# Attention scores from fp32r parts in 64-row tiles, with a ring of three wide PSUM buffers

### What does this kernel compute?

```python
B, S, HID, NH, HD = 2, 2048, 256, 16, 16
q, k = proj(wq, bq), proj(wk, bk)            # float32, b h s d
q = q * cos + rotate_half(q) * sin
k = k * cos + rotate_half(k) * sin
scores = einsum('bhqd,bhkd->bhqk', q, k) / sqrt(HD)
attn = softmax(scores, axis=-1)
x = layernorm(x + (attn @ v) @ wo.T + bo)
topw, sel = top_k(x @ Wg, 3)                 # cw: softmax weights of the chosen experts
h = gelu(einsum('bsd,edh->ebsh', x, Wup) + bup)
y = einsum('ebsh,ehd->ebsd', h, Wdown) + bdown
x = layernorm(x + einsum('bse,ebsd->bsd', cw, y))
```

### Which lines change?

Scores no longer come from bf16 parts. GpSimd writes a rounded fp32r copy of each value and the remainder, in three blocks of 16 rows; with the two rows for the maximum an operand has 50 rows, and two heads lie in one operand, at rows 0 and 64. Each matmul of scores covers one head's 50 rows and 512 columns; two of them fill a 1024-column PSUM buffer, in the first pass as in the second. There are three such buffers, which both passes use in turn. An exponential now covers two heads (128x1024), a row maximum two heads of 512 keys each. The product with V comes in two halves of 256 queries. The turned operands and the maximum's rows, which VectorE and ScalarE stored, are now both stored by ScalarE. The loop over groups, which was a hardware loop, is unrolled. Places of the diff are left out where only an old line goes; the old functions stand above.

```diff
-VW = 20
-SPLIT = 6 * HD
-ROWS = SPLIT + 2
+VW = 18
+HALF_Q = QC // 2
+PPG = HPG // 2
+HROWS = 64
+BLOCK1, BLOCK2, MAXROW, BLOCK3 = 0, HD, 2 * HD, 2 * HD + 2
+USED = BLOCK3 + HD
+KQ = S // 512
...
-    kq = sb("kq", [P, 2, 2, HPG, S], bf16)
-    identf, identb = sb("identf", [P, P]), sb("identb", [P, P], bf16)
-    aug = sb("aug", [P, 2, 2, TPB, SPLIT], bf16)
-    rem = sb("rem", [P, TPB, HD])
+    kq_raw = sb("kq_raw", [P, 2 * 2 * PPG * S])
+    kq = nc.alloc_sbuf_tensor_at("kq", [P, 2, 2, PPG, S], f32r, offset=kq_at)
+    identf = sb("identf", [P, P])
+    aug = sb("aug", [P, 2, 2, TPB // 2, P])
     vw = sb("vw", [P, 2, TPB, HPG, VW])
     probs = sb("probs", [P, 2, HPG, QC])
     part = sb("part", [P, QC])
-    mpart = sb("mpart", [P, HPG, NQ, S // SW])
-    nmax = sb("nmax", [P, NQ])
-    nm = sb("nm", [P, 2, NQ, 2], bf16)
+    mpart = sb("mpart", [P, 2, NQ, KQ, 2])
+    nmax = sb("nmax", [P, NQ, 2])
+    nm = sb("nm", [P, 2, NQ, 2, 2])
...
+    bdn_sb = carve(free, 2, D)
...
-    wide = [nc.alloc_psum_tensor(f"wide{i}", [P, SW], f32) for i in range(2)]
-    banks = [wide[i // 2][:, (i % 2) * 512:(i % 2 + 1) * 512] for i in range(4)]
-    banks += [nc.alloc_psum_tensor(f"bank{i}", [P, 512], f32) for i in range(4, 8)]
+    wide = [nc.alloc_psum_tensor(f"wide{i}", [P, SW], f32) for i in range(3)]
+    banks = [wide[i // 2][:, (i % 2) * 512:(i % 2 + 1) * 512] for i in range(6)]
+    banks += [nc.alloc_psum_tensor(f"bank{i}", [P, 512], f32) for i in range(6, 8)]
...
-    NK = S // SW
-    N_S = HPG * TPB * NK
-    N_T = HPG * 2 * 2
-    N_M = HPG * NQC
+    N_S = NQC * PPG * NQ * KQ
+    N_T = PPG * 2 * 4
+    N_M = NQC * PPG
     N_STEP = NQC * TPB
+    LEAD = PPG * NQ * KQ + 6
+    T_STEPS = 40
...
+    def ring_of_max(n):
+        return (n if n < LEAD else 2 * n - LEAD + 1) % 3
+    def ring_of_scores(m):
+        return (LEAD + m + min(m, NG * N_S - LEAD)) % 3
+    def place(n):
+        g, n = divmod(n, N_S)
+        qc, n = divmod(n, PPG * NQ * KQ)
+        pair, n = divmod(n, NQ * KQ)
+        return g, qc, pair, n // KQ, n % KQ
+    def max_due(m):
+        n = LEAD + m
+        return n if n < NG * N_S else None
+    def rows_due(n):
+        n -= 3
+        return [n // (NQ * KQ)] if 0 <= n < NG * N_S and n % (NQ * KQ) == NQ * KQ - 1 else []
+    def turns_due(g, step, pair):
+        k = 2 * step + pair
+        return [N_T * (g + 1) + u for u in range(N_T) if u * 2 * T_STEPS // N_T == k and g + 1 < NG]
...
+                for pair in range(PPG):
+                    if pair == 1:
+                        if g >= 2:
                             pool.wait_ge(s_pv, N_STEP * (g - 1))
                         nc.gpsimd.tensor_copy(vw[:, slot, :, :, 0:HD],
                                               v_all[:, g].rearrange("p t (h d) -> p t h d", d=HD)).then_inc(s_vw, 1)
...
                     for o in range(2):
...
+                        for half in range(2):
+                            k = (PPG * g + pair) * 4 + 2 * o + half
+                            if k >= 4:
+                                pool.wait_ge(s_T, 2 * k + 2 - 8)
+                            tiles = slice(half * (TPB // 2), (half + 1) * (TPB // 2))
+                            src = qk[:, g, tiles, o * GW + pair * 2 * HD:o * GW + (pair + 1) * 2 * HD].rearrange("p t (h d) -> p t h d", h=2)
+                            whole = aug[:, o, half].rearrange("p t (h c) -> p t h c", h=2)
+                            def col(b):
+                                return whole[:, :, :, b:b + HD]
+                            again, rest = (BLOCK2, BLOCK3) if o == 0 else (BLOCK3, BLOCK2)
+                            nc.gpsimd.tensor_copy(col(BLOCK1).bitcast(f32r), src).then_inc(s_high, 1)
+                            nc.gpsimd.tensor_copy(col(again).bitcast(f32r), src).then_inc(s_aug, 1)
+                            pool.wait_ge(s_high, k + 1)
+                            nc.gpsimd.tensor_tensor(col(rest), src, col(BLOCK1), ALU.subtract).then_inc(s_aug, 1)
...
+            misc, ring = Latest(), [Latest() for _ in range(3)]
+            def turn_parts(k):
+                g, u = divmod(k, N_T)
+                pair, o, c = u // 8, u // 4 % 2, u % 4
+                misc.clear()
+                pe.wait_ge(s_aug, 2 * (k // 2 + 1))
+                for t in range(4):
+                    last = nc.tensor.transpose(banks[7][:, t * P:(t + 1) * P], aug[:, o, c // 2, c % 2 * 4 + t, :], identf[:, :])
+                last.then_inc(s_T, 1)
+                misc.last = (s_Tev, k + 1)
+            def max_scores(n):
+                g, qc, pair, t, quarter = place(n)
+                if qc == 0 and t == 0 and quarter == 0:
+                    pe.wait_ge(s_Tev, N_T * g + 8 * (pair + 1))
+                buffer = ring_of_max(n)
+                ring[buffer].clear()
+                t = qc * NQ + t
+                for hh in range(2):
+                    at_ = slice(HROWS * hh, HROWS * hh + USED)
+                    last = nc.tensor.matmul(wide[buffer][:, hh * 512:(hh + 1) * 512], kq[at_, g % 2, 0, pair, t * P:(t + 1) * P],
+                                            kq[at_, g % 2, 1, pair, quarter * 512:(quarter + 1) * 512], start=True, stop=True)
+                last.then_inc(s_S, 1)
+                ring[buffer].last = (s_Sred, n + 1)
+            def max_rows(m):
+                misc.clear()
+                pe.wait_ge(s_nm, m + 1)
+                for t in range(NQ):
+                    for hh in range(2):
+                        row = HROWS * hh + MAXROW
+                        last = nc.tensor.matmul(banks[7][row:row + 2, t * P:(t + 1) * P], nm[:, m % 2, t, hh, :], identf[:, :],
+                                                start=True, stop=True, tile_position=(0, row))
+                last.then_inc(s_M, 1)
+                misc.last = (s_Mev, 2 * (m + 1))
+            def scores(g, step, pair):
                 qc, kt = step // TPB, step % TPB
...
+                m = PPG * (N_STEP * g + step) + pair
                 if kt == 0:
...
+                    pe.wait_ge(s_Mev, 2 * (N_M * g + PPG * qc + pair + 1))
+                buffer = ring_of_scores(m)
+                ring[buffer].clear()
+                for hh in range(2):
+                    at_ = slice(HROWS * hh, HROWS * hh + USED)
+                    last = nc.tensor.matmul(wide[buffer][:, hh * 512:(hh + 1) * 512], kq[at_, g % 2, 1, pair, kt * P:(kt + 1) * P],
+                                            kq[at_, g % 2, 0, pair, qc * QC:(qc + 1) * QC], start=True, stop=True)
+                last.then_inc(s_ST, 1)
+                ring[buffer].last = (s_exp, m + 1)
+            def pv(n, half):
+                g, step = divmod(n, N_STEP)
                 qc, kt = step // TPB, step % TPB
...
+                if half == 0:
+                    if step == 0:
+                        pe.wait_ge(s_vw, g + 1)
+                    if kt == 0 and (g or qc):
+                        pe.wait_ge(s_pve, NQC * g + qc)
+                    pe.wait_ge(s_exp, PPG * (n + 1))
+                part_q = slice(half * HALF_Q, (half + 1) * HALF_Q)
                 for h in range(HPG):
...
+                    last = nc.tensor.matmul(banks[6][32 * h:32 * h + VW, part_q], vw[:, g % 2, kt, h, :], probs[:, n % 2, h, part_q],
+                                            start=(kt == 0 and half == 0), stop=(kt == TPB - 1), tile_position=(0, 32 * h),
+                                            skip_group_check=True)
+                if half == 1:
+                    last.then_inc(s_pv, 1)
+            def outputs(k):
                 misc.clear()
...
+                pe.wait_ge(s_pve, k + 1)
                 for t in range(QC // P):
                     last = nc.tensor.transpose(banks[7][:, t * P:(t + 1) * P], part[:, t * P:(t + 1) * P], identf[:, :])
                 last.then_inc(s_O, 1)
...
+                misc.last = (s_Oev, k + 1)
+            for k in range(N_T // 2):
+                turn_parts(k)
+            for n in range(LEAD):
+                max_scores(n)
+                if n % 2 == 0 and n < N_T:
+                    turn_parts(N_T // 2 + n // 2)
+                for m in rows_due(n):
+                    max_rows(m)
+            for g in range(NG):
                 for step in range(N_STEP):
...
+                    n = N_STEP * g + step
+                    for pair in range(PPG):
+                        scores(g, step, pair)
+                        if n:
+                            pv(n - 1, pair)
+                        i = max_due(PPG * n + pair)
+                        if i is not None:
+                            max_scores(i)
+                        for m in rows_due(LEAD + PPG * n + pair):
+                            max_rows(m)
+                        for k in turns_due(g, step, pair):
+                            turn_parts(k)
+                    if n % TPB == 3 and n > TPB:
+                        outputs(n // TPB - 1)
+            for half in range(2):
```

(168 more changed lines are left out.)

93 lines of the change are left out of this document (9 added, 84 removed).

### Where does the old version spend its time?

The page is one execution under the profiler, slowest core; times in us unless marked ns, Lnnn a source line. Parts: engine busy times, 40 slices in busy tenths (PEclk is TensorE's granted clock), DMA queues, the critical chain, the costliest instruction groups (busy, mean ns, idle before and its releaser), DMA issues.

```text
span 2857.2 us, 52625 instructions
## 1 busy us (share of the span) xinstructions
PE 2597.7 (91%) x16512; PEld 1362.0 (48%) x16512; DVE 2243.2 (79%) x3753; ACT 1880.4 (66%) x3495; POOL 569.8 (20%) x796
## 2 busy tenths in 40 slices
PE   7789999999999999999999999978379999999993
PEld 3323223223223223223322222227279999999993
DVE  8898778778878878778778787707568998888885
ACT  0027777767777767777777677763168888888882
POOL 0332202202202202202203100015722222222222
PEclk9879999999999999999999999996589999999997
DMA  1000000000000000000001000003545464554434
GB/s 65 15 1 1 1 1 1 1 2 1 1 1 1 1 2 1 1 1 1 1 19 42 1 1 1 1 5 107 178 140 144 114 171 117 139 149 115 115 55 136
DMA packets 85336, 132.25 MB, mean 46 GB/s; under 512 B 15648, under 2 KB 74400, under 8 KB 79008
## 3 DMA queue, kind: packets, MB, share of 16 engines
q1 hardware_dynamic: 63264, 101.21, 11.2%
q0 software_dynamic: 21888, 28.72, 5.4%
HBM read 164.52 MB, written 40.87 MB: 72 GB/s over the span
## 4 chain that ended last, share of the span: by engine, by line
PE 80%; DVE 8%; issue 4%; ACT 3%; POOL 3%; DMA 1%; ACTq 0%; SPq 0%; POOLq 0%; DVEq 0%
PE bank L584 19%; PE bank L596 18%; PE wide L554 14%; PE bank L716 12%; PE wide L735 6%; PE bank L735 6%; POOL slots L477 3%; PE bank L541 2%; ACT probs L787 2%; DVE mpart L931 1%; PE bank L562 1%; PE wide L701 1%; DVE qk L909 1%; DVE kq L906 1%; DVE kq L903 1%
## 5 line engine op out<-in xcount | busy, mean ns | idle before, releaser
L787 ACT ACTIVATE probs<-bank 128x512 f32<-128x512 f32 x2048 | 1166.2, 596 | 452.2 <-PE bank L584 420.4
L931 DVE TENSOR_REDUCE mpart<-wide 128x1 f32<-128x1024 f32 x1024 | 1222.7, 1219 | 302.3 <-PE wide L554 299.1
L584 PE MATMUL bank<-kq 98*128 98x512 bf16 x2048 | 780.7, 386 | 45.6 <-ACT probs L787 16.6
L554 PE MATMUL wide<-kq 96*128 96x512 bf16 x2048 | 625.8, 388 | 18.8 <-DVE mpart L931 10.0
L584 PEld LDWEIGHTS bank<-kq 98*128 98x128 bf16 x2048 | 195.1, 96 | 887.2 <-ACT probs L787 740.1
L596 PE MATMUL bank<-probs,vw 128*20 128x512 f32 x4096 | 541.1, 600 | 8.1 <-ACT probs L787 5.8
L716 PE MATMUL bank<-w_r,h_r 128*128 128x256 f32 x2880 | 384.3, 283 | 1.2 <-DVE kq L1141 1.2
L716 PEld LDWEIGHTS bank<-w_r,h_r 128*128 128x128 f32 x2880 | 362.6, 192 | 1.4 <-DVE kq L1141 1.4
L488 POOL DMA_INDIRECT acc<-kq,dest x120 | 194.0, 1617 | 547.3 <-DVE kq L1141 506.7
L554 PEld LDWEIGHTS wide<-kq 96*128 96x128 bf16 x2048 | 193.0, 99 | 130.3 <-DVE mpart L931 24.2
L735 PE MATMUL wide<-x_r,w_r 128*128 128x256 f32 x1440 | 209.2, 289 | 6.4 <-DVE w_r L1093 4.9
(11 more groups left out here) (148 smaller groups left out, 2257.4 us busy)
## 6 DMA issues: line engine op xcount, KB each, us to landing
v_all<-w_exp SPq DMA_DIRECT2D x120, 1024.0 KB
kq<-slots SPq DMA_DIRECT2D x60, 264.0 KB, 3.1
bdn_sb<-b_exp SPq DMA_DIRECT2D x60, 128.0 KB, 2.1
kq<-x_t SPq DMA_DIRECT2D x8, 512.0 KB, 3.6
v_all<-x SPq DMA_DIRECT2D x4, 1024.0 KB, 9.8
acc<-kq SPq DMA_DIRECT2D x4, 1024.0 KB, 4.7
v_all<-acc SPq DMA_DIRECT2D x4, 1024.0 KB, 9.9
out<-v_all SPq DMA_DIRECT2D x4, 1024.0 KB, 4.5
```

Source lines behind the costliest of these rows:

```text
L554: last = nc.tensor.matmul(wide[i % 2][:, c * 512:(c + 1) * 512], kq[0:SPLIT, slot, 0, h, t * P:(t + 1) * P], kq[0:SPLIT, slot, 1, h, half ...
L584: nc.tensor.matmul(banks[4 + h % 2][:, :], kq[0:ROWS, slot, 1, h, kt * P:(kt + 1) * P], kq[0:ROWS, slot, 0, h, qc * QC:(qc + 1) * QC], sta ...
L787: nc.scalar.activation(probs[:, step % 2, h, :], banks[4 + h % 2][:, :], ACT.Exp, scale=float(1.0 / np.sqrt(HD))).then_inc(s_exp, 1)
L931: nc.vector.tensor_reduce(mpart[:, h, i // NK, i % NK:i % NK + 1], wide[i % 2][:, :], X, ALU.max).then_inc(s_Sred, 1)
```

### How fast was the old version?

| | before |
|---|---|
| time, median of 3 | 2863.57 us (2860.51 to 2864.18) |
| span of the profiled execution | 2857.2 us |
| TensorE matmul busy | 2597.7 us (91%) |
| VectorE busy | 2243.2 us (79%) |
| ScalarE busy | 1880.4 us (66%) |
| GpSimd busy | 569.8 us (20%) |
| exponentials | 2048 of 128x512 |
| row maxima of the first pass | 1024 of 128x1024 |

### What happened to the run time?

New time over old: 0.9665, so faster.

The new kernel takes 2765.43 us (2762.95 to 2770.39) against 2862.34 us, a ratio of 0.9665 [0.9653, 0.9677]: faster by 97 us, where 282 us were forecast, and inside the range.

The account below looks back on a forecast made before the run. No engine's instructions filled a step of 3.40 us; ScalarE and VectorE mostly waited for in-order TensorE. With VectorE then setting the pace at 2.8 us, 512 x 0.6 = 307 us less, 285 kept, gave 2580 us, range 2480 to 2790.

Parts of the forecast that it names:

- the price of a step: Attention's 512 steps: each falls from 3.40 us to 2.8 us, 512 x 0.6 = 307 us less in all.
- the term of 22 us: Attention: allowance for unequal steps and fetches of unrolled code, which lowers the gain of 307 us to 285 us.
- ScalarE's added stores: ScalarE in attention: the stores it gains give about 0.15 us a step back.
- The plain step, 2.8 us forecast: Attention after the change: VectorE sets the pace with about 2.5 us, and handovers bring the step to 2.8 us.
- the ring's hand-overs: PSUM buffer ring in attention: handovers between the three engines add to VectorE's 2.5 us, making 2.8 us a step.
- about 0.8 us off: TensorE in attention: two heads' matmuls overlap in row tiles, taking about 0.8 us from its 3.26 us a step.
- The side forecast: Score matmuls on TensorE: if row tiles do not overlap, the kernel takes about 2800 us.
- fp32r costs no more a column than bf16: Matmuls on TensorE: fp32r costs no more a column than bf16 seems to, 256 columns in 133 ns.
- ScalarE, 2.38 to 2.04 us: Exponentials on ScalarE: 1024 columns should take 1.02 us, so a step has 2.04 us for 2.38.
- The slower end: TensorE's clock falls towards half, score and V matmuls double, a step takes 3.6 us, time 2965 us; slower given 0.10.
- the condition: TensorE in attention: gaps let its clock, 0.99 before, fall towards half, giving 3.6 us a step.

### Why was the prediction right in direction and wrong in size?

**The main cause.** The kernel got 97 us faster (2765.4 us, ratio 0.9665) because the score matmuls of two heads lie side by side in 64-row tiles: with both reading all rows, so that they follow one another, it took 2996.5 us, 231 us more and 4.7% over the kernel before (that kernel computes the attention of the two heads' summed scores). Two things ate most of that gain. A chain of hand-overs sets the plain step at 2.81 us: with only the first-pass matmuls moved ahead of the V product the kernel took 2652.7 us, 113 us less. The forecast had room for this one, with 2.8 us. And the steps that are longer than plain, most of them with small work in them or just ahead, add 208 us; for these the forecast had 22 us.

**The step that failed: the price of a step.** The forecast took 3.40 us a step before, a mean over all steps, and set it against 2.8 us after, built up from plain steps alone: 0.6 x 512 = 307 us, less 22 us for unequal steps and fetches of unrolled code (no run shows what such fetches take). Like against like, the plain step went from 3.04 to 2.81 us, 0.23 x 512 = 118 us, and the mean from 3.36 to 3.22 us. Above 511 plain steps attention spent 167 us before and 208 us after. So the term of 22 us was mis-sized by 186 us, about the whole miss (282 us forecast, 97 measured). The forecast priced ScalarE's added stores, 0.15 us a step, but not the small matmuls that stand in TensorE's line.

**Where the rest went.** Attention's 1720.5 us became 1644.3 us. Plain steps gave 118 us. The steps across two groups gave 32 us more, which the forecast did not have: the old kernel emptied its queues at each group, 6.4 us for a step, and at the two turns of its hardware loop 11.3 and 11.5 us; in the new one it is 3.16 us. This is read from the two traces; unrolling was not tried by itself. The other unequal steps took 75 us back. By kinds, always above the kernel's own plain step: the steps with the maximum's rows had 73 us and have 96; those with turned operands and no rows 50 and 72; those with outputs alone 0 and 9; those with no small work 7 and 27, many of these right behind a step that has some. Of the 75 us some 10 are the clock: the first seven steps took 33.5 us at the lower level, and the same seven of the next six groups 23.2 us each.

A step with the maximum's rows takes 4.11 us, 1.3 over a plain one. Half of that is the float32 form of its matmuls, which hold TensorE 0.97 us; made of bf16 numbers they hold it 0.32 us, the step takes 3.45 us and the kernel 24 us less. The stores' place on ScalarE is not the cause: with them moved behind the next exponential the kernel was 16 us slower and not faster, and that goes with more time at the lower clock (71 us of attention for 41). What turned operands cost was not tried by itself; four float32 transposes hold TensorE 0.59 us, where eight bf16 ones held it 0.45 us. Another 13 us came ahead of the first exponential, and the experts' stage did not change (941.7 and 942.0 us).

**The plain step, 2.8 us forecast and 2.81 measured.** The forecast had VectorE set the pace with 2.5 us and added 0.3 us for the ring's hand-overs. The sizes held: VectorE has 2.46 us of maxima and waits 0.35 us. But no row stood behind the 0.3 us, and that it came so near is in part luck, since VectorE does not set the pace. A buffer that comes free feeds the score matmuls, not VectorE's own next work, and the V product of 0.56 us stands between the two: a row maximum 1.23 us, then 0.05 to the scores, 0.42 to the V product, 0.56 to the first-pass matmuls, 0.55 to their row maximum, together 2.81 us. The order is the cause: with the first-pass matmuls ahead of the V product the step was 2.61 us, and with the V product whole in one half-step it was 3.24 us though TensorE had 0.12 us less to do. Whether a fourth buffer would do the same was not tried.

**TensorE, "about 0.8 us off".** This held: from start to start in the new trace a half-step without waits is 0.34 us for the first-pass pair, 0.32 for the scores and 0.56 for half the V product, 2.43 us a step, and with the overlap prevented it is 3.37 us, so that the overlap takes 0.94 us off. (That 2.43 is near the 3.26 - 0.8 = 2.46 us of the forecast says little, since 3.26 is a mean with the small work in it.) The side forecast, about 2800 us if row tiles do not overlap, failed: it was 2996.5 us, as TensorE then fills every step (busy 596.0 us from 400 to 1000 us). In the new trace the two matmuls of a pair start 3 ns apart. A pair is followed by another after 0.24 us where the V product was moved away, and after 0.34 us where it is the first behind the V product; no run here shows the cause of the 0.10 us. That fp32r costs no more a column than bf16 held too, nearly: of two score matmuls that follow one another, each of 512 columns, the second starts 0.23 us behind the first in fp32r (the kernel without the overlap) and 0.22 us in bf16 (the kernel before).

**ScalarE, 2.38 to 2.04 us.** The duration was right (1024 ns for 1024 columns) and the time was worth nothing: with each exponential cut in two again the kernel took 2770.1 us, 5 us more. The forecast had not counted on it, since VectorE was to set the pace.

**The slower end, 2965 us by a falling clock.** In the trace before, TensorE stood still three times for more than 4 us in attention (4.5, 4.7 and 5.5 us, from 623.8, 1059.2 and 1569.7 us on), and in each of these pauses its granted clock went to 0.50, for 6.8 us. At that level two first-pass matmuls start 0.43 us apart instead of 0.22, and a V product (from 1576.5 us on) holds TensorE 1.85 us instead of 0.99. In the new kernel the clock was granted at 1.00 from 400 to 1000 us, though TensorE had gaps (563.9 us busy), but it did fall in two places: it was at 0.50 over the first 31 us of attention, and again for 10 us from 1502 us on, in a wait of TensorE's for VectorE of 8.4 us. Attention had 41 us at the lower level, where it had 21 us before. So the condition came true for 2.5% of attention and cost some 10 us at its start, where the forecast had taken the whole of it at half clock.

### What carries over to other kernels?

Price a step by kinds (plain, with small work, across groups) before and after, and never a mean against a built-up plain one. When TensorE gets faster, follow each buffer that comes free to the next work of the engine that freed it: what stands in line between is on the path, and its order can be worth more than the change (here 113 us against 97). Small float32 matmuls that share the queue of large ones cost by their hold on TensorE (here 0.97 us, where bf16 ones held it 0.32), so their precision deserves the same look. Before a difference of 10 or 20 us is put down to an edit, compare the time at the lower clock in both traces: it took 7 us off one edit's gain here, and made another, worth next to nothing, look slower than it was.

### What did the hardware show?

- Two fp32r matmuls of 50 rows and 512 columns in two row tiles start 3 ns apart, and the pair gives way to the next in 0.34 us (0.24 at best); reading 114 rows each, a pair takes 0.57 us.
- At the lower clock (0.50 granted) the first seven steps of the new kernel's attention took 33.5 us, where the same steps of later groups took 23.2 us.
- In the new kernel's trace one step takes 11.8 us (from 1498 us): VectorE's cast and subtraction on 128x8 numbers took 4.07 and 4.41 us instead of 0.17 each, while GpSimd added 128x2048 tiles. The kernel before has such a step too (11.0 us), so it is no part of the difference.
- The turn of the old kernel's hardware loop left TensorE without matmuls for 4.7 us, in no engine's busy time. The timeline of the kernel before, between two groups:

```profile
1059.63 0.42 DVE L946 TENSOR_TENSOR qk<-bank,rsum 128x256 f32 x1
1063.88 0.10 PEld L584 LDWEIGHTS bank<-kq 98*128 98x128 bf16 x1 [4.93 <-issue]
```

  VectorE's last work of the group ends at 1060.05 us, and the first score matmul of the next group starts 3.8 us later. In the trace TensorE's branch at the loop's end alone takes 3.52 us there (from 1060.19 us), and 3.33 us at the other turn; those of VectorE and ScalarE take 0.04 to 0.06 us.
